# A transformer sandwich on one core: the chain over 20 slots, maxima in four banks, batch 0's stacks built by TensorE

### What is the reference?

```python
x = x + ln(attention(ln(x)))     # 8 x 512 x 128; 16 heads of 8; ALiBi bias; softmax over 512 keys
x = x + ln(lora_ffn(ln(x)))      # x @ base_w.T + b + sum_e softmax(router)_e * (x @ A) @ B_e * 2
x = x + ln(wkv(ln(x)))           # second layer norm, token mix, scan over the 512 positions
x = x + ln(moe(ln(x)))           # 8 experts 128 -> 512 -> 128, relu, shares of the two best, mean
```

### Which lines change?

The chain's pieces are put further apart, from slot 23.9 to 43.9 of a batch, and the experts begin at slot 46 in place of 40. The maxima's products go round four banks (0, 1, 4, 5) until slot 44, when the experts take two of them. Batch 0's stacks are not sent through DRAM: TensorE multiplies the split parts by selection matrices (16 builds of four products each), and ScalarE copies each result into the stack. Products that nobody reads are issued on TensorE during the first loads. Weights move to SyncE's queue and are issued early; the folding of w1 moves from slot 24 to slot 3.6. A third residual buffer replaces two of the buffers for normed values.

```diff
-MOE_AT = 40
+MOE_AT = 46
 CHAIN = [
-    (23.9, "heads_all"), (24.4, "attn_mm"), (24.9, "res_a"), (25.4, "stats_b"), (25.9, "norm_b"),
...
-    (35.4, "res_c"), (35.9, "stats_d"), (36.4, "norm_d"), (36.9, "moe_t"), (37.4, "gate"),
-    (37.9, "share"), (38.4, "share_t"),
-    (56.36, "expert_sum"), (57.1, "yt"), (57.4, "stats_do"), (57.9, "res_d")]
+    (23.9, "heads_all"), (24.9, "attn_mm"), (25.5, "res_a"), (26.0, "stats_b"), (26.6, "norm_b"), (27.4, "lora_t"),
...
+    (41.9, "moe_t"), (42.9, "gate"), (43.4, "share"), (43.9, "share_t"),
+    (MOE_AT + 16.36, "expert_sum"), (MOE_AT + 17.1, "yt"), (MOE_AT + 17.4, "stats_do"), (MOE_AT + 17.9, "res_d")]
+BUILDS = 2 * PAIRS
+BUILD_BANKS = (2, 3, 6)
+WIDE_SLOTS = 44
+BANKS_MAX_WIDE = (0, 1, 4, 5)
...
+    add(-28.0, "weights", 0)
+    add(-27.0, "expert_weights", 0, 0)
+    add(-15.2, "select", 0)
...
+    for e in range(EXPERTS):
-        add(24.75 + e, "fold", 0, e)
+        add(3.6 + 0.5 * e, "fold", 0, e)
...
+    for at, products in ((-14.15, 13), (-13.45, 2), (-13.15, 2), (-12.0, 10)):
+        add(at, "keep_busy", 0, products)
+    for k in range(BUILDS):
+        add(-11.9 + 0.05 * k if k < 4 else 0.25 + 0.2 * (k - 4), "build", 0, k)
...
+def bank_of_max(n):
+    return BANKS_MAX_WIDE[n % 4] if n < HG * WIDE_SLOTS else BANK_MAX[n % 2]
+def maxima_before(n):
+    if n < HG * WIDE_SLOTS:
+        return n - 3
+    return n - 1
...
-        x_res = [sb(f"x_res{k}", [P, NT, D]) for k in range(2)]
+        x_res = [sb(f"x_res{k}", [P, NT, D]) for k in range(3)]
...
+            def built(b, k):
+                act.wait_ge(S["built"], k + 1)
+                act.activation((q_stack, k_stack)[k % 2][:, b % 2, k // 2, :], ps[:, BUILD_BANKS[k % 3], :], ACT.Copy
+                               ).then_inc(S["built_copied"], 1)
...
-                    if n >= 2:
-                        pe.wait_ge(S["s1_used"], n - 1)
+                    if b == 0 and i == 0:
+                        pe.wait_ge(S["built_copied"], 2 * c + 2)
+                    if maxima_before(n) > 0:
+                        pe.wait_ge(S["s1_used"], maxima_before(n))
...
+            def build(b, k):
+                c, i = k // 2, k % 2
...
+                out = ps[:, BUILD_BANKS[k % 3], :]
+                mm(out, picked_const[0:(BIAS_ROWS, CONST_ROWS)[i], :], const_rows[i], stop=False)
+                for part in range(3):
+                    last = mm(out, picked[i][part][:, P * c:P * c + P], qk_parts[i][:, part, :], start=False, stop=(part == 2))
+                last.then_inc(S["built"], 1)
...
+            def keep_busy(b, products):
+                pe.wait_ge(S["bias_rows_loaded"], LOADED_BIAS)
+                for _ in range(products):
+                    mm(ps[:, BANK_Z, :], diag[:, 0, :], diag[:].to_broadcast([P, NT, P]))
```

More of the change, by code:

```diff
@@ L64, with block_at @@
 CHAIN = [
-    (23.9, "heads_all"), (24.4, "attn_mm"), (24.9, "res_a"), (25.4, "stats_b"), (25.9, "norm_b"),
[L66 to L69, removed]
-    (35.4, "res_c"), (35.9, "stats_d"), (36.4, "norm_d"), (36.9, "moe_t"), (37.4, "gate"),
-    (37.9, "share"), (38.4, "share_t"),
-    (56.36, "expert_sum"), (57.1, "yt"), (57.4, "stats_do"), (57.9, "res_d")]
-WEIGHT_DMAS = 30
-STACK_DMAS = 2 * len(SLOTS)
-STACKS_AT, STACKS_EVERY = -9.9, 0.4
+    (23.9, "heads_all"), (24.9, "attn_mm"), (25.5, "res_a"), (26.0, "stats_b"), (26.6, "norm_b"), (27.4, "lora_t"),
+    (28.4, "route"), (28.9, "outer"), (29.9, "outer_t"), (30.9, "lora_mm"), (31.3, "stats_bo"), (31.9, "res_b"),
+    (32.4, "stats_c"), (33.4, "norm_c"), (33.9, "wkv_t"), (33.95, "delta"), (34.6, "mix_k"), (34.9, "wkv_k"),
+    (35.2, "mix_v"), (35.9, "wkv_v"), (36.3, "mix_r"), (36.6, "wkv_num"), (36.9, "wkv_r"), (37.5, "wkv_gate"),
+    (38.3, "wkv_mul"), (38.9, "wkv_out"), (39.4, "stats_co"), (40.0, "res_c"), (40.5, "stats_d"), (41.2, "norm_d"),
+    (41.9, "moe_t"), (42.9, "gate"), (43.4, "share"), (43.9, "share_t"),
+    (MOE_AT + 16.36, "expert_sum"), (MOE_AT + 17.1, "yt"), (MOE_AT + 17.4, "stats_do"), (MOE_AT + 17.9, "res_d")]
+STACK_DMAS = 2 * len(SLOTS)
+STACKS_AT, STACKS_EVERY, STACKS_EVERY_FIRST = -9.9, 0.4, 0.7
+BUILDS = 2 * PAIRS
+BUILD_BANKS = (2, 3, 6)
+WIDE_SLOTS = 44
+BANKS_MAX_WIDE = (0, 1, 4, 5)
+def block_at(b, n):
+    return SLOTS_OF_BATCH * b + MOE_AT + 0.5 * n
 def make_plan():
@@ L86, in make_plan @@
     add(-29.0, "constants", 0)
[L87 to L93, removed]
-    for e in range(EXPERTS):
-        add(24.75 + e, "fold", 0, e)
-    for k, name in enumerate(("fold_gate", "b1_rows")):
-        add(32.75 + k, name, 0)
+    add(-28.0, "weights", 0)
+    add(-27.0, "expert_weights", 0, 0)
+    add(-15.2, "select", 0)
+    add(3.3, "tables", 0)
+    for e in range(EXPERTS):
+        add(3.6 + 0.5 * e, "fold", 0, e)
+    for k, name in enumerate(("fold_gate", "b1_rows", "bias_out", "centre")):
+        add(7.8 + 0.3 * k, name, 0)
+    for k in range(EXPERTS):
+        add(15.3 + 0.9 * k, "expert_weights", 0, k + 1)
+    for at, products in ((-14.15, 13), (-13.45, 2), (-13.15, 2), (-12.0, 10)):
+        add(at, "keep_busy", 0, products)
+    for k in range(BUILDS):
+        add(-11.9 + 0.05 * k if k < 4 else 0.25 + 0.2 * (k - 4), "build", 0, k)
     for b in range(BATCH):
         base = SLOTS_OF_BATCH * b
-        for at, name in PREPARE + CHAIN:
+        for at, name in PREPARE:
+            if (b, name) == (0, "v_mm"):
+                at = -12.55
+            if (b, name) == (1, "load_x"):
+                at = -27.5 - base
+            if b > 0 or name != "store_parts":
+                add(base + at, name, b)
+        for at, name in CHAIN:
             add(base + at, name, b)
-        for k in range(STACK_DMAS):
-            add(base + STACKS_AT + STACKS_EVERY * k, "stack", b, k)
+        if b > 0:
+            for k in range(STACK_DMAS):
+                add(base + STACKS_AT + (STACKS_EVERY if b > 1 else STACKS_EVERY_FIRST) * k, "stack", b, k)
         for g in range(GROUPS):
@@ L110, in make_plan @@
         for e in range(EXPERTS):
-            add(base + max(MOE_AT - 1.5, MOE_AT + 2 * e - 5.0), "share_row", b, e)
-            add(base + MOE_AT + 2 * e - 1.3, "x_share", b, e)
+            first = block_at(b, HB * e)
+            add(max(block_at(b, 0) - 1.5, first - 5.0), "share_row", b, e)
+            add(first - (1.3 if e > 0 else 0.8), "x_share", b, e)
         for n in range(UNITS_E):
[L114 to L117, removed]
+            at = block_at(b, n)
+            add(at, "expert_up", b, n)
+            add(at + 0.05, "hidden", b, n)
+            add(at + (0.8 if n % 2 else 0.85), "expert_down", b, n)
     for s in range(SLOTS_OF_BATCH * BATCH + LAG):
@@ L248, in layer_norms_attention_lora_wkv_moe_kernel @@
         rstd = {n: sb(f"rstd_{n}", [P, NT]) for n in LN}
-        normed = {n: sb(f"normed_{n}", [P, NT, D]) for n in LN}
+        normed = {n: sb(f"normed_{n}", [P, NT, D]) for n in ("a", "b", "c", "d", "do", "ao")}
+        normed["bo"] = normed["co"] = normed["ao"]
         shift = {n: sb(f"shift_{n}", [P, NT]) for n in "abcd"}
@@ L261, in layer_norms_attention_lora_wkv_moe_kernel @@
         v_aug = sb("v_aug", [P, 2, NT, HEADS, DH + 1])
-        biased = sb("biased", [P, 2, SEQ], BF16)
+        biased = sb("biased", [P, 4, SEQ], BF16)
         maxima = sb("maxima", [P, 2, HG * NT])
@@ L304, in layer_norms_attention_lora_wkv_moe_kernel @@
         moe_t = sb("moe_t", [P, SEQ])
+        picked = [[ap[:].bitcast(BF16) for ap in tiles_] for tiles_ in (mixed, (exp_k, exp_r, kv))]
+        picked_const = delta[:].bitcast(BF16)[0:CONST_ROWS, 0:P]
+        const_rows = [den[:].bitcast(BF16)[0:rows, k * SEQ:(k + 1) * SEQ] for k, rows in enumerate((BIAS_ROWS, CONST_ROWS))]
         wo_plain = moe_t[:, 0:D]
@@ L315, in layer_norms_attention_lora_wkv_moe_kernel @@
             qk_hi qk_rest1 qk_mid qk_lo parts_stored low_stored stacks_loaded
+            const_rows_s picked_cleared picked_s built built_copied loaded_w1
             misc_ready misc_free s1_ready s1_used s2_ready exp_done near_done max_hi_s mrow pv_done heads_t_s inv_s
@@ L323, in layer_norms_attention_lora_wkv_moe_kernel @@
         block = ctx.enter_context(nc.Block())
-        by_buffer = lambda stack, par, lo, n: stack[HALF * par + lo:HALF * par + lo + n, :, :, :].rearrange(
-            "p k h n -> p (k h) n")
+        second_buffer = lambda stack, par, lo, n: stack[HALF * par + lo:HALF * par + lo + n, 1, :, :]
         loads_pre = [(ident[:], t["ident"]), (wq[:], t["wq"]), (wk[:], t["wk"]), (bq[:], t["bq"]), (bk[:], t["bk"]),
@@ L332, in layer_norms_attention_lora_wkv_moe_kernel @@
         loads_attn = [
-            (by_buffer(k_stack, par, BIAS_ROW, CONST_ROWS), t["k_rows"][:, 0:1, :].to_broadcast([CONST_ROWS, HEADS, SEQ]))
+            (second_buffer(k_stack, par, BIAS_ROW, CONST_ROWS), t["k_rows"][:, 0:1, :].to_broadcast([CONST_ROWS, PAIRS, SEQ]))
             for par in range(2)]
         loads_attn += [
```

(129 more changed lines are left out.)

### What did one profiled run look like?

One profiled execution on the slowest core, in us unless ns is written; L12 is line 12 of the kernel. 1 busy time (PEld: TensorE's weight loads), 2 busy tenths in 40 slices (PEclk: granted clock), 3 DMA queues, 4 the chain that ended last, 5 costly groups with the idle time before them and its releaser, 6 DMA issues.

```text
span 1107.0 us, 13701 instructions
## 1 busy us (share of the span) xinstructions
PE 966.4 (87%) x4085; PEld 353.2 (32%) x4085; DVE 619.9 (56%) x2063; ACT 585.2 (53%) x1132; POOL 471.1 (43%) x864
## 2 busy tenths in 40 slices
PE   2077678676999999999999999999999999998997
PEld 1011113122333343333333332334333433443443
DVE  2166577676658565766576666756675654315100
ACT  4035465555556656566566556756555566433332
POOL 3023353444455445455445445634543455322210
PEclk9998889878999999999999999999999999989999
DMA  3236021003110320013101310131001000110110
GB/s 76 77 91 155 19 64 34 10 12 85 50 29 21 79 66 30 11 51 96 36 11 44 83 58 11 39 81 53 14 9 39 21 20 20 47 31 9 39 48 10
DMA packets 43769, 49.21 MB, mean 44 GB/s; under 512 B 7981, under 2 KB 32870, under 8 KB 42150
## 3 DMA queue, kind: packets, MB, share of 16 engines
q1 hardware_dynamic: 40604, 47.73, 16.1%
q10 hardware_dynamic: 3090, 0.60, 0.3%
HBM read 39.25 MB, written 8.52 MB: 43 GB/s over the span
## 4 chain that ended last, share of the span: by engine, by line
PE 66%; DVE 12%; DMA 5%; issue 4%; SPq 4%; ACT 3%; POOL 3%; ACTq 1%; POOLq 0%; DVEq 0%
PE ps L722 62%; DVE biased L1001 4%; DMA x_row<-shares 2%; PE ps L733 2%; SPq L430 2%; DMA k_stack<-qk_parts_dram 2%; PE ps L824 1%; DVE mixed L1076 1%; POOL x_share L555 1%; DMA shares<-share_t 1%; SPq L410 1%; ACTq L582 1%; DVE den L1084 1%; SPq L438 1%; DVE x_res L968 1%
## 5 line engine op out<-in xcount | busy, mean ns | idle before, releaser
L1001 DVE CUSTOM_DVE_ANT_0 biased<-ps,band 128x512 bf16<-128x512 f32 x512 | 330.9, 684 | 233.3 <-PE ps L722 231.9
L544 POOL TENSOR_TENSOR probs<-probs,near 128x128 f32<-128x128 f32 x512 | 242.7, 482 | 337.8 <-ACT probs L635 331.7
L635 ACT ACTIVATE probs<-ps 128x512 f32<-128x512 f32 x512 | 278.9, 598 | 67.2 <-PE ps L722 66.2
L722 PE MATMUL ps<-hidden,w 128*128 128x512 f32 x512 | 283.7, 636 | 0.0
L692 ACT ACTIVATE hidden<-ps 128x512 f32<-128x512 f32 x256 | 152.4, 596 | 244.4 <-PE ps L722 244.1
L722 PE MATMUL ps<-x_share,w 128*128 128x512 f32 x512 | 265.2, 600 | 1.9 <-POOL x_share L555 1.9
L722 PE MATMUL ps<-k_stack,q_stack 60*128 60x512 bf16 x512 | 172.2, 410 | 51.8 <-DMA k_stack<-qk_parts_dram 28.6
L722 PE MATMUL ps<-q_stack,k_stack 62*128 62x512 bf16 x512 | 164.4, 400 | 13.9 <-DMA q_stack<-max_parts 11.2
L722 PE MATMUL ps<-probs,v_aug 128*9 128x512 f32 x1024 | 142.8, 632 | 8.1 <-POOL probs L544 8.0
L722 PEld LDWEIGHTS ps<-hidden,w 128*128 128x128 f32 x512 | 81.8, 189 | 150.6 <-issue 102.0
L555 POOL TENSOR_TENSOR x_share<-x_row,h_t_d 128x512 f32<-128x512 f32 x64 | 81.6, 1276 | 106.2 <-DMA x_row<-shares 58.3
(11 more groups left out here) (210 smaller groups left out, 909.4 us busy)
## 6 DMA issues: line engine op xcount, KB each, us to landing
x_row<-shares SPq DMA_DIRECT2D x64, 256.0 KB, 3.9
qk_parts_dram<-qk_parts SPq DMA_DIRECT2D x96, 64.0 KB
q_stack<-qk_parts_dram SPq DMA_DIRECT2D x48, 128.0 KB
k_stack<-qk_parts_dram SPq DMA_DIRECT2D x48, 128.0 KB
w<-in_w SPq DMA_DIRECT2D x16, 256.0 KB, 5.5
x_in<-in_x SPq DMA_DIRECT2D x8, 256.0 KB, 4.1
q_stack<-max_parts SPq DMA_DIRECT2D x128, 2.0 KB
x_skip<-in_x SPq DMA_DIRECT2D x8, 256.0 KB, 3.0
```

Source lines behind the costliest of these rows:

```text
L544: pool.tensor_tensor(block_, block_, near[:, head(g, r), :], ALU.mult).then_inc(S["near_done"], 1)
L635: act.activation(probs[:, step % 2, r, :], ps[:, BANK_EXP[v % 2], :], ACT.Exp, scale=SLOPES[head(step // NT, r)]).then_inc(S["exp_done"], 1)
L722: return pe.matmul(out, lhs, rhs, start=start, stop=stop, skip_group_check=True, **kw)
L1001: dve.tensor_tensor_reduce(biased[:, u % 2, :], ps[:, BANK_MAX[u % 2], :], band[:, (NT - 1 - i) * P:(NT - 1 - i) * P + SEQ], 1.0, LOWEST, ...
```

### What were the times without the change?

| what | before |
|---|---|
| median of 3 runs (lowest to highest) | 1103.2 us (1102.88 to 1104.1) |
| profiled execution: own time, span | 1108.82 us, 1107.0 us |
| TensorE busy | 966.4 us, 87% |
| VectorE busy | 619.9 us, 56% |
| ScalarE busy | 585.2 us, 53% |
| GpSimd busy | 471.1 us, 43% |
| TensorE's waits for VectorE's maxima (L1001), 100 to 300 us | 14.6 us, 26 times |
| one maximum on VectorE (L1001, 128 x 512) | 684 ns, 512 of them |

### Did it help?

Run time went down by 0.64%.

The changed kernel takes 1098.56 us (median of 11 runs, 1095.07 to 1101.54) against 1105.98 us for the kernel before in 11 runs (1102.43 to 1111.93). The ratio is 0.9936, 95% interval 0.9917 to 0.9954: faster by 0.6%, where 4.6% was forecast. The profiled execution took 1095.07 us, with a span of 1093.3 us. It is the shortest of the 11, so the spans of the two profiled executions differ by 13.7 us, the medians by 7.4.

A forecast was written before the change was run, and what follows sets the result against it. Start bound by the DRAM trip, attention by VectorE's load once four banks end its waiting, stretch with experts by full TensorE; 1103 - 23 + 5 - 41 + 20 - 12 = 1052 us, 8 times in 10 between 1022 and 1080.

The forecast's parts named there:

- The start: Batch 0's stacks built on TensorE: first scores near 28 us, -23 us; the 16 builds share TensorE with first slots, +5 us.
- The attention stretch: 46 slots of attention at 4.8 us, 221 us against 262 before, with VectorE's load as the floor: -41 us.
- this queue: Weights and batch 1's stacks on one SyncE queue, among latencies holding attention slots at 5.5 to 6.3 us: about 1120 us.
- The forecast that the clock would rise here: In the attention stretch, less idling should also leave TensorE's clock higher; no size given.
- The tail: Six slots of experts run behind the attention, at 3.3 us a slot: +20 us.
- the last: Chain over 20 slots hides some waits of the last batch and the small ones of each period: -12 us.

### Why was the prediction near in its gains and wrong in the sum?

The main cause of the small gain is a new collision in the order of the work, worth 25 us: the spread moved one layer norm's statistics of a batch onto those of a later batch, GpSimd works them off one behind the other, and ScalarE and TensorE stand behind. With the statistics of the later batch moved 0.7 slots earlier and nothing else, the changed kernel took 1073.26 us in place of 1098.56, inside the range that was forecast (1022 to 1080).

A slot is the plan's unit of time; a batch's attention takes 16 of them, and 16 slots with experts are a period. The lead at a slot is how much earlier the changed kernel reaches it, in the two profiled executions.

- The start, forecast as 23 us gained and 5 given back for the builds: the first score product came at 28.3 us in place of 50.8, 22.5 us earlier, and the lead at slot 4 was 15.7 us. So 6.8 us were given back. Nearly right.
- The attention stretch, forecast as 41 us gained because VectorE need not wait for the next product with four banks: the lead grew by 38.6 us between slots 4 and 48. The size is right, the reason given is only a part, so the match is in part luck. With the maxima in two banks all the time the changed kernel took 1108.21 us, so the banks brought 9.7 us; with four, TensorE's waits for the maxima fell from 30.7 to 11.1 us and those for the exponentials rose from 7.0 to 19.7. Slots 40 to 48 took 47.4 us in place of 56.3, and TensorE was busy 39.7 us there in place of 55.4, as the experts start six slots later; a part of these 9 us is the banks', as with two banks the same slots took 51.0. A third part is a wait that went: TensorE stood 11.2 us for the maxima's rows on their way into the stack by DMA, and 1.6 us after the change (1.1 with two banks). In the kernel before, SyncE issued weights and the stacks of batch 1 from 89.0 to 108.9 us and a group's rows behind them; this queue was forecast as a way to a slower result. No run moved the weights alone, and what brought the remainder was not tried apart. The forecast that the clock would rise here is not borne out: between slots 4 and 48 it was 0.89 before and 0.90 after.
- The tail, forecast as 20 us more for six slots of experts: behind slot 128 the kernel before took 197.7 us, 178.9 of them with TensorE busy, and the changed one 207.4 with 194.6 busy. That is 15.7 us more work and 6.0 us less idling, +9.7 us.
- The step that failed was the last: that the chain over 20 slots would hide waits of the last batch "and the small ones of each period", for 12 us. It had no working behind it. The tail's part came, 6.0 us. But a period did not shrink from 116.3 us, of which TensorE idled only 2.8; it rose to 123.4, and the five periods from slot 48 to 128 took 30.9 us more. With the statistics moved, the same five took 11.9 us more than before, so 19.0 of the 30.9 us are the collision. The two statistics also met near slot 32, ahead of these periods: slots 32 to 36 took 31.6 us, and 27.7 with the statistics moved. The forecast read the chain as a line of its own and gave every piece moved a free place. In the kernel before the two statistics were 2.6 slots apart (29.9 and 32.5); in the changed one 0.1 (32.4 and 32.5, counted from the earlier batch), and this could be seen in the plan by adding three batches of 16 slots to the place of the later batch's statistics, -15.5.

The collision costs more than the wait itself. TensorE stood for 4.0 us, and then its granted clock was 0.50 for 3.0 us, the lower of its two levels, with 2.08 us for a pair of products that takes 1.02 at full clock. The Trainium skill, "TensorE: Matmul & The Clock Gate", Part 1, has the clock gated down when TensorE idles and released by activity. The trace agrees, as 0.50 follows the 4.0 us.

Put into the kernel before, the same collision made pauses of 2.3 us, and the kernel took 1123.32 us, 17 us more than without. Behind two of four such pauses the clock stayed at 1.00 and the four slots around them took 31.3 us in place of 28.2; behind the other two it fell (0.79 and 0.53 in the next 3 us) and they took 32.4. So the collision cost some 3 us with the clock up, and about 1.1 us more where it fell.

ScalarE's part is its order. The expert's `hidden` (the relu between its two products) had its input at 529.0 us and could run, but stood in the plan behind `normed_a`, the later batch's normed values, which waited 5.8 us for its shift; `hidden` started at 534.1. The same page of the Trainium skill, in the section "Architectural detail" on the array, calls the queues of ScalarE and VectorE strict first-in-first-out. The trace agrees with it here. Of the 5.8 us, 2.8 passed while GpSimd still worked on the earlier batch's steps with the later batch's moments there; the moments themselves also came late on VectorE, behind those of the earlier batch, and no run tried the two orders apart.

What stays open: without the collision a period is still 119.2 us, 2.9 above that of before. TensorE idles 5.3 us of it in place of 2.8. The waits that it shows there are small ones (1.7 us for the maxima, 1.0 for the transposed input of WKV, whose bank the next batch's transposes want at the same slot, 1.0 for GpSimd's products, 0.8 and 0.7 for two copies); none was tried by itself.

### What carries over to other kernels?

When a plan repeats every period, fold all batches onto one period before moving a piece, and look engine by engine at what it lands on: the later batch's early pieces count as much as its own chain. A piece whose input comes late should not stand ahead of the work that feeds the full engine; this is argued from the order on ScalarE, as no run moved the waiting piece itself. And a wait taken off an engine counts only up to its next wait: with four banks TensorE waited 19.6 us less for the maxima and, the collision left out, 11.1 us more for the exponentials. The engine that a wait is put down to may itself have stood: TensorE's longest wait for the exponentials, 5.7 us, was the collision, as ScalarE stood 6.9 us at the normed values ahead of them.

### What was not expected of the hardware?

The length of a pause of TensorE did not settle whether its clock fell. A pause of 4.0 us in the changed kernel was followed by 3.0 us at a granted clock of 0.50. With the collision put into the kernel before, four pauses of 2.3 us were followed by 3 us at 1.00, 1.00, 0.79 and 0.53; and in the tail of the kernel before itself, a pause of 2.05 us, which ended at 1000.16 us, was followed by 3 us at 0.65.

In the attention stretch the clock scatters though TensorE does nearly the same work: between slots 4 and 48 it was 0.90 in the profiled execution of the changed kernel, 0.84 in that with the statistics moved (222.2 and 227.5 us for the stretch), though nothing in it is meant to run slower. One kernel shows it too: with the statistics moved, the four executions took 1083.6 us at a mean granted clock of 0.955 and 1072.5 to 1073.9 us at 0.971 to 0.973.
